# Down products in four PSUM banks, VectorE's outputs after its statistics, and one block of maxima moved into gate and up

### What does this kernel compute?

```python
def h_bitlinear(x, w):
    xq = act_quant(fwht(x))      # per token: scale = 127 / max|fwht(x)|, then round
    wq = weight_quant(w)         # ternary
    return jnp.einsum('bsh,oh->bso', xq, wq)

gate = h_bitlinear(hidden_states, w_gate)          # 512 -> 2048
up = h_bitlinear(hidden_states, w_up)              # 512 -> 2048
return h_bitlinear(jax.nn.silu(gate) * up, w_down) # 2048 -> 512

x = x + tanh(g_xattn) * xattn(layernorm(x), ctx, ctx)
x = x + tanh(g_ffn) * ffn(layernorm(x), w_gate, w_up, w_down)
```

### What does the change do?

The four down products of a unit go to banks 7, 4, 5 and 2 in place of 7, 6, 7, 6, so none waits for an output any more; after the last of them TensorE waits until three outputs are done. VectorE does all four statistics first and then the four outputs, where one output stood ahead of the statistics. In `split_and_inputs` the maxima of Z's block 3 go from step 14 of the transform to its end, and block 5 goes from the end into `gate_up`, where blocks 5, 6 and 7 now stand behind column blocks 0, 1 and 2; `chain` and its transpose on TensorE come one column block later.

```diff
--- before.py
+++ after.py
@@ -204,13 +204,13 @@
 
         FIRST_TURN, FIRST_HAD, SECOND_TURN = (0, 3, 6, 9), (2, 5, 8, 11), (6, 9, 12, 15)
         INPUT_PEAK, INPUT_ROUND = {3: 0, 6: 1, 9: 2, 12: 3}, {4: 0, 7: 1, 10: 2, 13: 3}
-        PEAKS = {5: 0, 8: 1, 11: 2, 14: 3}
+        PEAKS = {5: 0, 8: 1, 11: 2}
         Y_BANKS, Z_BANKS = (4, 5, 3), (6, 7)
 
         LAST_DVE, LAST_ACT = (0, 2, 4, 6), (1, 3, 5, 7)
         AHEAD = 11
         KEPT_OUT = {1: 1, 3: 2, 5: 3}
-        KEPT_TO, LAST_TO = (0, 1, 2, 6), (7, 0, 1, 2)
+        DOWN_TO, KEPT_TO, LAST_TO = (7, 4, 5, 2), (0, 1, 2, 6), (7, 0, 1, 2)
         ABS_DVE = {b: (3 * b,) for b in range(5)}
         ABS_ACT = {**{b: (3 * b + 1, 3 * b + 2) for b in range(5)}, 5: (15,)}
         SHIFT = {7: (0, 1), 8: (2,), 9: (3, 4), 10: (5,), 11: (6, 7), 12: (8,), 13: (9, 10), 14: (11,), 15: (12, 13)}
@@ -826,7 +826,7 @@
                             last = pe.matmul(ps[:, banks[ob % n], :], tern_gu[:, ob // 2, m, j, P * (ob % 2):P * (ob % 2) + P],
                                              q1_t[:, j, :], start=(j == 0), stop=(j == NJ - 1))
                         last.then_inc(sem(name), 1)
-                    if chain is not None and ob == 3:
+                    if chain is not None and ob == 4:
                         reach_apart(pe, sem("ones_set"),
                                     (sem("mz_done"), chain.times(8, 8)),
                                     (sem("y_low"), chain.times(16, 16)))
@@ -881,10 +881,11 @@
                 for tb in range(UB):
                     reach(pe, sem(f"turned{tb}"), u.times(32, 32))
                     if tb == 1:
-                        reach(pe, sem("h_done"), u.times(NC, 2 * NC - 1))
-                    if tb > 1:
-                        reach(pe, sem("out_done"), u.times(UB, tb - 1))
-                    product(7 - tb % 2, tb, q2_t, 0, NC).then_inc(sem("d_done"), 1)
+                        reach(pe, sem("c_rd"), u.times(1, 1))
+                    if tb == 3:
+                        reach(pe, sem("gs_done"), u.times(NC, 2 * NC))
+                    product(DOWN_TO[tb], tb, q2_t, 0, NC).then_inc(sem("d_done"), 1)
+                reach(pe, sem("out_done"), u.times(UB, UB - 1))
 
             def project_kept(tb, first=0, end=NC):
                 pe.wait_ge(sem(f"turned{tb}"), 32 * (NU - 1))
@@ -1357,8 +1358,8 @@
                     if s in PEAKS:
                         peak(prev, PEAKS[s])
                 input_scales(batch(u, UB - 1))
+                peak(prev, 3)
                 peak(prev, 4)
-                peak(prev, 5)
 
             def gate(u, ob):
                 reach(dve, sem("g_done"), u.times(NC, ob + 1))
@@ -1419,7 +1420,7 @@
                 dve.tensor_scalar(q[:, 8 * p:8 * p + 8, :], Z[:, 8 * p:8 * p + 8, :], MAGIC, MAGIC,
                                   ALU.add, ALU.subtract).then_inc(sem("rounded"), 1)
 
-            def output(u, tb, f_tok=f_tok, banks=(7, 6, 7, 6)):
+            def output(u, tb, f_tok=f_tok, banks=DOWN_TO):
                 dve.wait_ge(sem("d_done"), u.times(UB, tb + 1))
                 xv = x_all[:, u.times(UB, tb), :]
                 dve.scalar_tensor_tensor(xv, ps[:, banks[tb], :], f_tok[:, tb:tb + 1], xv, ALU.mult, ALU.add
@@ -1460,9 +1461,9 @@
                         if ob == 8:
                             down_scale()
                     else:
-                        if ob < 2:
-                            peak(prev, 6 + ob)
-                        if ob == 4:
+                        if ob < 3:
+                            peak(prev, 5 + ob)
+                        if ob == 5:
                             chain(prev)
                         if ob == 7:
                             chain_end(prev)
@@ -1481,15 +1482,11 @@
                 gates_and_chain(Index(i, 1), Index(i, 0), more=True)
                 rounding(Index(i, 0), 6)
                 rounding(Index(i, 0), 7)
+                for tb in range(UB):
+                    front_statistics(Index(i, 2), tb)
                 dve.wait_ge(sem("c_f"), Index(i, 0).times(1, 1))
-                output(Index(i, 0), 0)
-                front_statistics(Index(i, 2), 0)
-                front_statistics(Index(i, 2), 1)
-                front_statistics(Index(i, 2), 2)
-                front_statistics(Index(i, 2), 3)
-                output(Index(i, 0), 1)
-                output(Index(i, 0), 2)
-                output(Index(i, 0), 3)
+                for tb in range(UB):
+                    output(Index(i, 0), tb)
             kept_u, u = Index(None, NU - 2), Index(None, NU - 1)
             keep_scales(kept_u)
             split_and_inputs(kept_u, u)
```

### What does the profiler show before the change?

How to read it: one execution, slowest core, us unless ns; L and a number is a source line. 1 busy time by engine, 2 the same in 40 slices (tenths; PEclk the granted TensorE clock), 3 DMA queues, 4 the chain that set the end, 5 groups by cost and what they waited for, 6 DMA issues and landing times.

```text
span 483.5 us, 9053 instructions
## 1 busy us (share of the span) xinstructions
PE 464.0 (96%) x3110; PEld 299.9 (62%) x3130; DVE 397.2 (82%) x771; ACT 280.6 (58%) x453; POOL 214.5 (44%) x313
## 2 busy tenths in 40 slices
PE   8999999999999999989999989999989999999997
PEld 7665656665665534468844559854458864469654
DVE  4889988798878649859998967998985999889891
ACT  4478886677778668877635217543306653347460
POOL 4245455978987444744006834202935300850000
PEclk9999999999999999999999999999999999999999
DMA  7999011021032022001100650100361110163087
GB/s 225 316 349 352 18 50 20 14 56 24 13 89 55 11 93 94 1 1 22 25 1 2 119 140 12 22 11 0 74 140 49 23 24 0 31 83 63 0 130 219
DMA packets 68182, 35.89 MB, mean 74 GB/s; under 512 B 50288, under 2 KB 62960, under 8 KB 68144
## 3 DMA queue, kind: packets, MB, share of 16 engines
q1 hardware_dynamic: 67728, 34.61, 28.2%
q10 hardware_dynamic: 416, 0.79, 0.5%
HBM read 19.26 MB, written 4.19 MB: 49 GB/s over the span
## 4 chain that ended last, share of the span: by engine, by line
PE 57%; DVE 18%; issue 16%; POOL 3%; DMA 2%; ACT 1%; SPq 1%; DVEq 1%; POOLq 0%
PE ps L826 12%; PE ps L601 10%; PE ps L584 9%; PE ps L627 6%; PE ps L854 4%; PE ps L644 4%; PE ps L875 3%; DVE y_split L1346 2%; DVE wst L1366 2%; DVE wst L1371 2%; PE ps L609 2%; DVE mz L1385 2%; PE ps L681 1%; DVE st L1162 1%; DVE reg L1419 1%
## 5 line engine op out<-in xcount | busy, mean ns | idle before, releaser
L826 PE MATMUL ps<-wst 128*128 128x512 bf16 x499 | 111.7, 379 | 0.7
L1199 DVE TENSOR_REDUCE reg<-ps 128x4 f32<-128x512 f32 x128 | 82.0, 685 | 25.6 <-PE ps L601 24.7
L546 POOL TENSOR_TENSOR reg_rest<-reg_rest,z_sc 128x1024 f32<-128x1024 f32 x24 | 50.9, 2156 | 92.5 <-DVE z_sc L1409 92.5
L601 PE MATMUL ps<-reg 32*128 32x256 f32 x512 | 86.7, 400 | 1.3 <-DMA reg<-in_k_t 0.8
L826 PEld LDWEIGHTS ps<-wst 128*128 128x128 bf16 x512 | 49.2, 98 | 59.4 <-DVE wst L1366 1.5
L949 ACT ACTIVATE reg<-ps 128x1024 f32<-128x1024 f32 x64 | 65.4, 1022 | 35.6 <-PE ps L609 35.3
L1081 ACT ACTIVATE wst<-wst 128x512 f32<-128x512 f32 x64 | 40.1, 628 | 64.7 <-DVE wst L1366 64.6
L584 PE MATMUL ps<-reg 32*128 32x512 f32 x256 | 71.9, 639 | 0.0
L854 PE MATMUL ps<-had_f,wst 128*128 128x128 f32 x512 | 67.2, 276 | 1.3 <-DVE wst L1371 1.3
L854 PEld LDWEIGHTS ps<-had_f,wst 128*128 128x128 f32 x512 | 64.1, 191 | 4.8 <-DVE wst L1371 2.2
L601 PEld LDWEIGHTS ps<-reg 32*128 32x128 f32 x512 | 58.7, 184 | 6.4 <-ACT reg L971 1.4
(11 more groups left out here) (164 smaller groups left out, 729.8 us busy)
## 6 DMA issues: line engine op xcount, KB each, us to landing
wst<-in_w SPq DMA_DIRECT2D x16, 512.0 KB, 8.7
reg<-in_w SPq DMA_DIRECT2D x8, 512.0 KB, 5.3
out<-x_all SPq DMA_DIRECT2D x16, 256.0 KB, 2.4
x_all<-in_x SPq DMA_DIRECT2D x3, 1024.0 KB, 8.6
reg<-in_k_t SPq DMA_DIRECT2D x32, 32.0 KB, 2.3
reg<-in_v SPq DMA_DIRECT2D x4, 256.0 KB, 4.3
x_all<-in_x ACTq DMA_DIRECT2D x1, 512.0 KB, 5.1
reg_rest<-reg SPq DMA_TRANSPOSE x20, 3.0
```

The lines of the kernel that those rows point to most:

```text
L546: pool.tensor_tensor(z, z, sc, ALU.mult).then_inc(sem("z_scaled"), 1)
L601: last = pe.matmul(ps[:, row_banks(r) + m, 256 * g:256 * g + 256], q_t[n % 4][strip(i), P * h:P * h + P], kpad[n // CHUNK % 2][strip(i), n ...
L826: last = pe.matmul(ps[:, banks[ob % n], :], tern_gu[:, ob // 2, m, j, P * (ob % 2):P * (ob % 2) + P], q1_t[:, j, :], start=(j == 0), stop= ...
L1199: dve.tensor_reduce(neg_max[n % 2][:, g:g + 2, i + m, :], ps[:, row_banks(r) + m, :].rearrange("p (g a t) -> p g a t", g=2, a=2), AX_X, AL ...
```

### How fast was the old version?

| what | value |
|---|---|
| time, median of 3 runs | 484.61 us (484.45 to 484.64) |
| profiled execution: its time / its span | 485.26 / 483.5 us |
| TensorE matmul busy | 464.0 us (96%) |
| VectorE busy | 397.2 us (82%) |
| ScalarE / GpSimd busy | 280.6 / 214.5 us |
| 306 to 320 us, end of a transform: TensorE / VectorE busy | 13.06 / 13.72 of 14 us |
| 320 to 332 us, gate and up, first part | 11.92 / 11.86 of 12 us |
| 332 to 354 us, gate and up, rest | 21.90 / 19.73 of 22 us |
| 354 to 380 us, down products and next transform | 24.30 / 18.55 of 26 us |
| granted TensorE clock | 1.0 in every stretch |

### What was expected?

TensorE was taken to set the pace where the change acts, with VectorE close behind. 484.6 - 1.3 (maxima) - 1.4 (down products) = 481.9 us; predicted 482.0 us, range 480.6 to 483.9 us.

### Did it help?

The edit hardly moved the run time (-0.33%).

The kernel after the change took 483.29 us (median of 8 runs, 482.58 to 483.51), the kernel before 484.62 us (median of 8, 484.41 to 485.08). The ratio is 0.9967, with a 95% interval from 0.9958 to 0.9976: 1.6 us faster by the ratio (1.2 to 2.0), 1.3 us by the two medians.

A forecast was written before the change was run, and what follows sets the result against it.

The forecast's parts named there:

- 1.4 us for the down products: Down products, two passes: TensorE's 0.76 us wait and the output ahead of the statistics go; both paths about 0.7 us earlier.
- 1.3 us for the maxima: Transform's end and gate and up, three transforms: about 0.45 of 0.9 us kept in each, 1.3 us in all.
- The transform's end: End of each transform: without the block of maxima the last split, then gate and up, starts about 0.9 us earlier.
- The chain: In gate and up: chain 1.2 to 1.3 us later against 1.7 us slack, overdrawn by about 0.5 us.
- The rival feared most: Late chain stalls TensorE, about 1 us per unit, held outputs delay next transform: about 486 us; slower by over 0.2%: 0.06.

### Why was the prediction right or wrong?

The prediction had the kernel at 482.0 us, 2.6 us faster, within 480.6 to 483.9 us. It took 483.29 us: the direction and the range held, and the gain was half to two thirds of the forecast, 1.3 us by the medians and 1.6 us by the ratio (1.2 to 2.0). Of the forecast's two terms, 1.4 us for the down products and 1.3 us for the maxima, the first came as foreseen and the second was two to three times too large.

Times of the two kernels are compared below by the lead: the profiled execution of the kernel after was 1.53 us ahead in the second unit's transform and 1.72 us ahead at the down products in that unit's pass, from what came before, and only what a start moved beyond that is counted.

**The main cause: the statistics start earlier, and the four banks let them.** The next unit's layernorm statistics on VectorE feed GpSimd's front work, and TensorE's first turn of the next transform waits for that. With one output of 0.74 us no longer ahead of them, this path comes 0.65 us earlier in each of two passes. With the down products' part alone (four banks and the new order) the kernel took 483.49 us, 0.9974 of the time before, 1.3 us less. With the four banks alone, which closed TensorE's gap of 0.76 us among the products, it took 484.74 us, a ratio of 1.0001: TensorE waited 1.19 us for GpSimd instead. With the new order alone, in the old two banks, it took 492.97 us, a ratio of 1.0167. So neither half works by itself. The Trainium skill, "PSUM — Partial Sum Buffer", in its summary of rules for kernel authors, says that while a matmul runs, a reader of PSUM should be in a different bank. These kernels keep to that by semaphores, and the trace shows the price: in two banks, with the outputs late, a product stood 4.50 us until its bank had been read.

**The down products, foreseen at 1.4 us: right in size.** The prediction said that TensorE's path and the front work's path both move by about 0.7 us per pass. The front work moved by 0.65 us (360.48 - 358.11 less the lead of 1.72), TensorE's products by 1.03 us (the next transform's first matmul, 364.71 - 361.96 less 1.72). What counts is the later of the two, the front work: TensorE is ready 0.53 to 0.65 us before it, and 0.65 us per pass, 1.3 us in all, is what the kernel gained.

**The transform's end, foreseen as 0.9 us earlier: a little too large.** The prediction took the block of maxima away from the last split, so that TensorE's last pair, and with it gate and up, comes earlier. TensorE's last pair ended 1.06 us sooner (319.56 - 316.97 less the lead of 1.53). But gate and up also needs the DMA transpose of the last rounded input, whose place didn't change (issued at 316.55 before and 315.00 after, and landing 2.4 us later, at about 317.4). It became the next wait, and gate and up started only 0.76 us sooner (319.80 - 317.51 less 1.53). The prediction had not asked what else gate and up waits for.

**The chain, foreseen to use up half of the gain: the mechanism right, the size wrong.** The chain (VectorE's scales from the maxima, which TensorE turns in its second transposes) comes one column block later, and the prediction said that TensorE would then wait for it. The chain had been ready 1.7 us before its use; a chain 1.25 us later would let TensorE keep the difference, 0.45 us per unit. TensorE did wait, 0.51 us in every unit. Kept were 0.13 to 0.16 us per unit, 0.44 us in all where 1.3 were forecast. This is the step that failed, and the trace of the second unit accounts for it. The chain came 1.36 us later, not 1.25 (its last operation began at 330.21 before and at 330.04 after, with the lead of 1.53). And its slack was not all usable: from the end of the chain's last operation to its use 1.67 us lay in the kernel before, but a waiting TensorE starts only 0.15 us after that end (330.26 and 330.41), which leaves 1.52 us. 1.52 - 1.36 is the 0.16 us kept. The start of gate and up, 0.76 us in place of 0.9 us sooner, has no part in this shortfall: VectorE, which makes the chain, goes from the maxima straight to the first gate (316.73 + 2.33, and 318.98), so it does not wait for that start, and once TensorE waits for the chain, an earlier start only makes the wait longer.

With the maxima's part alone the kernel took 484.35 us, a ratio of 0.9988, 0.6 us less. With the chain put back to its old place in the changed kernel, and one more block of maxima at the transform's end for it, the wait of 0.51 us went, and 0.37 to 0.39 us per unit were kept by the trace in place of 0.13 to 0.16. It took 482.44 us, a ratio of 0.9951 against 0.9967 for the whole change, about 0.8 us better, though the intervals of the two ratios overlap. So the late chain gave back part of the gain. Neither of the two places tried for the block of maxima was free: among the gates it made the chain late, and at the transform's end it made the first gate late, and TensorE waited for gates.

**What stays open.** The terms in the trace add up to 1.7 us, the ratio gives 1.6 us and the medians moved by 1.3 us. The interval of the ratio, 1.2 to 2.0 us, holds all three, so nothing more can be said of the rest. Between the start of gate and up and the second transposes the lead fell by 0.60 us (from 319.80 - 317.51 = 2.29 to 332.10 - 330.41 = 1.69), of which the trace lists 0.51 us as waiting for the chain; the other 0.09 us has no place.

**The rival feared most**, that late maxima and held outputs would make the kernel slower, at 486 us, needed a chain that stalls TensorE by more than the transform's end gave, 0.76 us, and outputs that delay the next transform. The stall was 0.51 us. The first output did come later, by 4.6 us (358.02 against 355.12, with the lead of 1.72), but the next transform waited for GpSimd and not for outputs.

### What carries over to other kernels?

Ask of a closed gap what the engine waits for next. Here TensorE's gap among the products was worth nothing until VectorE's statistics, which feed the wait behind it, were moved forward; the buffers (four banks) were only what made that order possible.

Where work is moved within a stretch in which an engine has no idle time, what stands behind it moves by its whole length. Compute the slack of the next result that another engine needs, less the time from a result to its use (0.15 us here), and list every other wait at the place that is to start earlier, before the difference of two near numbers is called a gain.

### What did the runs show of the hardware?

Not expected was the clock in the kernel with the new order but the old two banks. TensorE idled 4.50 us between two down products, and its granted clock in the records was then 0.50, the lower of its two levels (1.2 in place of 2.4 GHz), from 282.8 to 286 us, with 0.99 in the two microseconds after. The 32 matmuls took 8.69 us in place of 7.13, and 8.82 us in the second pass, so 3.3 us of the 8.2 us lost are the clock. TensorE's idle times of 0.5 to 1.3 us in the feed-forward part of the other kernels left the clock at 1.00. The Trainium skill, "TensorE: Matmul & The Clock Gate", section "What's actually happening", says that a gate in front of the array lets pass half of the pulses after the engine has been idle; this trace agrees.
